# Four engine queues of a two-layer transformer take the same pieces in other orders

**Trace summary.** One profiled execution on the slowest core, in us unless ns is written; L12 is line 12 of the kernel. 1 busy time (PEld: TensorE's weight loads), 2 busy tenths in 40 slices (PEclk: granted clock), 3 DMA queues, 4 the chain that ended last, 5 costly groups with the idle time before them and its releaser, 6 DMA issues.

```text
span 261.6 us, 5540 instructions; the slowest of 8 cores (258.1 to 261.6 us)
## 1 busy us (share of the span) xinstructions
PE 238.5 (91%) x1886; PEld 198.6 (76%) x1886; DVE 199.2 (76%) x661; ACT 148.1 (57%) x378; POOL 50.8 (19%) x82
## 2 busy tenths in 40 slices
PE   0999589999999879999999999997999999999995
PEld 0388457766778546899989988975666778999995
DVE  3568896999999997266768776547499699989842
ACT  1223747896898597863429842486746753452520
POOL 1244544475688320002000000000000000000000
PEclk9997959999999999999999999999999999999999
DMA  6996055002021599322000110070133000000000
GB/s 118 295 232 228 3 160 192 3 0 81 4 84 30 150 319 313 144 68 108 0 0 3 31 33 0 0 318 5 43 75 129 1 3 0 0 4 0 23 1 20
DMA packets 5937, 21.06 MB, mean 81 GB/s; under 512 B 1485, under 2 KB 2870, under 8 KB 5014
## 3 DMA queue, kind: packets, MB, share of 16 engines
q1 hardware_dynamic: 4686, 10.99, 15.0%
q0 software_dynamic: 864, 9.24, 10.1%
q10 hardware_dynamic: 360, 0.49, 0.7%
HBM read 19.53 MB, written 0.26 MB: 76 GB/s over the span
## 4 chain that ended last, share of the span: by engine, by line
PE 58%; DVE 24%; issue 7%; ACT 7%; DMA 2%; POOL 0%; ACTq 0%; DVEq 0%
PE bank L642 10%; DVE probs L1291 7%; PE bank L475 7%; PE bank L480 6%; PE bank L477 6%; PE bank L476 6%; DVE nmax L1283 5%; PE bank L846 4%; PE bank L703 3%; PE bank L734 3%; PE bank L748 2%; DVE rope_area L1229 2%; PE bank L492 2%; DMA aT_area<-in_lora_b 2%; PE bank L586 2%
## 5 line engine op out<-in xcount | busy, mean ns | idle before, releaser
L1007 ACT ACTIVATE h_area<-bank,b 128x256 f32<-128x256 f32 x64 | 25.3, 479 | 24.4 <-PE bank L642 15.4
L968 ACT ACTIVATE probs<-bank,nmax 128x256 f32<-128x256 f32 x64 | 29.8, 476 | 10.5 <-DVE nmax L1283 10.5
L1291 DVE TENSOR_SCALAR probs<-probs,rsums 128x256 f32<-128x256 f32 x64 | 31.6, 535 | 1.1
L642 PE MATMUL bank<-w,h_area 128*128 128x128 f32 x256 | 32.4, 278 | 0.0
L642 PEld LDWEIGHTS bank<-w,h_area 128*128 128x128 f32 x256 | 30.1, 192 | 1.1 <-issue 0.4
L1042 ACT ACTIVATE k_area<-bank,b 128x256 f32<-128x256 f32 x34 | 15.8, 474 | 22.2 <-PE bank L477 19.5
L475 PE MATMUL bank<-xT_l,w_h 128*128 128x256 f32 x88 | 26.6, 302 | 0.2
L477 PE MATMUL bank<-xT_h,w_h 128*128 128x256 f32 x88 | 25.4, 289 | 0.0
L480 PE MATMUL bank<-ident,probs 128*128 128x128 f32 x128 | 20.5, 291 | 4.4 <-DVE probs L1291 3.3
L480 PEld LDWEIGHTS bank<-ident,probs 128*128 128x128 f32 x128 | 14.3, 145 | 9.5 <-DVE probs L1291 5.9
L1283 DVE TENSOR_REDUCE nmax<-bank 128x2 f32<-128x512 f32 x32 | 21.3, 679 | 0.0
(11 more groups left out here) (208 smaller groups left out, 557.0 us busy)
## 6 DMA issues: line engine op xcount, KB each, us to landing
stage<-in_w SPq DMA_DIRECT2D x4, 544.0 KB, 4.9
w_h<-in_w POOLq DMA_DIRECT2D x1, 2176.0 KB, 17.7
stage<-in_w SPq DMA_DIRECT2D x4, 512.0 KB, 6.8
w<-in_w SPq DMA_DIRECT2D x1, 2048.0 KB, 15.3
w_0h<-in_w POOLq DMA_DIRECT2D x1, 2048.0 KB, 10.2
w_0l<-in_zeros POOLq DMA_DIRECT2D x1, 2048.0 KB, 10.1
wqkv<-in_zeros POOLq DMA_DIRECT2D x1, 1536.0 KB, 16.5
w<-in_w SPq DMA_DIRECT2D x1, 1088.0 KB, 12.2
```

Source lines behind the costliest of these rows:

```text
L642: mm = pe.matmul(bank[4 + ee % 2][:, t * D:(t + 1) * D], hT[:, (ee % 2) * 4 + c, t * P:(t + 1) * P], w2_0[:, 4 * (ee % E0) + c, :], start= ...
L968: act.activation(prob[:, i % 4, t, :], s_bank(i)[:, t * S:(t + 1) * S], ACT.Exp, bias=nmax[:, i % 4, t:t + 1], accum_out=psums[:, i % 4, t ...
L1007: act.activation(hT[:, c % 8, :], bank[n % 2][:, c % 2 * S:(c % 2 + 1) * S], ACT.Gelu, bias=b1_0[:, c % C0:c % C0 + 1]).then_inc(hid0_read ...
L1291: dve.tensor_scalar(prob[:, i % 4, t, :], prob[:, i % 4, t, :], rsums[:, i % 4, t:t + 1], None, ALU.mult).then_inc(prob_ready, 1)
```

**Timings so far.**

| engine | busy us | share of span | instructions |
|---|---|---|---|
| TensorE matmul (PE) | 238.5 | 91% | 1886 |
| TensorE weight load (PEld) | 198.6 | 76% | 1886 |
| VectorE (DVE) | 199.2 | 76% | 661 |
| ScalarE (ACT) | 148.1 | 57% | 378 |
| GpSimd (POOL) | 50.8 | 19% | 82 |

**Task.**

```python
x = x + attn0(layernorm(x))   # 16 heads of 64, 4 key/value heads, LoRA, rotary
x = x + ffn0(layernorm(x))    # 8 experts of 512, gelu, top 2, language router
x = x + attn1(layernorm(x))   # 16 heads of 8
x = x + ffn1(layernorm(x))    # 32 experts of 64, silu gate, top 4, and a shared one
```

**Change tried.** Only the four strings change. Each names the same pieces equally often, and every instruction, wait and buffer stays. The start and the end of the two longest, and the start of the others, are:

```diff
 TENSOR_ORDER = (
-    "foldw*3 xT0 roped*4 foldo values foldo roped scores roped scores roped scores turnp*2 xT0 scores turnp outs "
-    "roped turnp*2 roped outs scores roped turnp*2 roped scores turnp roped outs turnp values scores turnp outs "
...
-    "up1*3 spread1 up1*2 down1*4 cw1 up1 spread1 up1*2 spread1 up1*2 spread1 up1*2 spread1 up1*2 spread1 up1 "
-    "down1*3 spread1 down1*2 spread1 down1 spread1 down1*2")
+    "foldw xT0 foldw*2 roped*4 foldo values roped*2 scores*2 roped foldo scores turnp xT0 turnp*2 roped scores "
+    "roped outs turnp*2 roped outs roped scores turnp*2 roped scores*2 turnp values outs roped turnp*2 outs roped "
...
+    "spread1 down1*3 spread1 up1*3 spread1 up1*2 spread1 up1*2 down1*3 up1*3 down1 cw1 up1 spread1 up1*2 spread1 "
+    "down1*2 spread1 up1*2 spread1 up1*2 spread1 down1 spread1 up1*2 spread1 down1*3 spread1 down1*2")
 SCALAR_ORDER = (
-    "highw*3 high values high*3 highw high exps*3 high exps high probT*2 exps probT pair exps probT*2 high exps "
...
+    "highw*3 high*2 values highw high*2 exps*4 probT high probT high probT exps*2 probT pair high exps*2 pair "
...
 VECTOR_ORDER = (
-    "side0*8 side1 side0 sumw side0 side1 side0 sumw side0 loww side0 side1 side0 side1 sumw side1 spin side1 "
-    "spin sum spin foldo spin lowk sum foldo low spin side1 sumw max spin side1 max side1 max side1 max side1*2 "
...
-    "side1*3 end1 side1 spread1 up1*2 spread1 up1*2 spread1 up1*2 spread1 up1*4 spread1*4 end1")
+    "side0*12 side1*2 sumw side0 sumw loww side0 sumw side1 sumw side1 spin*3 sum*2 spin side1*3 lowk spin side1 "
+    "low foldo spin max*4 side1 spin side1 scale side1 scale side1 scale side1*2 max foldo spin lowk max scale*2 "
...
+    "spread1 up1*2 spread1*2 up1*2 spread1 up1*2 spread1*2 up1*2 end1 spread1 up1 spread1 end1")
 POOL_ORDER = (
-    "loww*2 sum*2 low*2 sum loww low sum*2 load0 low sum low sum low sum low sum*2 low low1*3 sum low1 low sum "
...
+    "loww*2 load0 sum*2 low loww sum low*2 sum*4 low*3 sum low low1 sum*2 low1*5 low sum*2 low1 low sum*2 low "
...
```

More of the change, by code:

```diff
@@ L75 @@
 TENSOR_ORDER = (
-    "foldw*3 xT0 roped*4 foldo values foldo roped scores roped scores roped scores turnp*2 xT0 scores turnp outs "
-    "roped turnp*2 roped outs scores roped turnp*2 roped scores turnp roped outs turnp values scores turnp outs "
-    "roped turnp scores roped turnp*2 scores roped turnp outs roped scores turnp*2 outs roped scores turnp*2 outs "
-    "roped scores turnp*2 roped outs roped scores outs turnp project0 turnp scores turnp project0 outs turnp "
-    "scores turnp outs turnp scores outs turnp*2 outs turnp turn2 turnp outs logits0 up0 turnp*2 up0 outs up0*2 "
[10 rows of a table removed]
@@ L92 @@
-SCALAR_ORDER = (
-    "highw*3 high values high*3 highw high exps*3 high exps high probT*2 exps probT pair exps probT*2 high exps "
-    "pair high exps probT*2 high exps probT exps high pair probT high exps values exps probT pair exps probT exps "
-    "high probT exps high exps pair probT*2 exps high exps pair probT*2 high exps*2 pair high probT*2 exps*2 high "
-    "exps pair probT*2 high pair exps probT high exps probT exps*2 pair probT*2 exps*2 pair probT*2 exps pair "
[4 rows of a table removed]
-VECTOR_ORDER = (
-    "side0*8 side1 side0 sumw side0 side1 side0 sumw side0 loww side0 side1 side0 side1 sumw side1 spin side1 "
-    "spin sum spin foldo spin lowk sum foldo low spin side1 sumw max spin side1 max side1 max side1 max side1*2 "
-    "scale spin scale*2 side1 max side1 scale max scale spin max lowk spin scale max scale spin max scale spin "
-    "max scale spin max scale max lowk scale max*2 spin scale*2 spin max scale max spin scale max scale spin "
-    "max*2 scale*2 spin max*2 scale*2 spin max*2 spin lowk scale spin max scale max scale max scale*2 max*2 scale "
[10 rows of a table removed]
+    "foldw xT0 foldw*2 roped*4 foldo values roped*2 scores*2 roped foldo scores turnp xT0 turnp*2 roped scores "
@@ new lines @@
+    "roped outs turnp*2 roped outs roped scores turnp*2 roped scores*2 turnp values outs roped turnp*2 outs roped "
+    "scores turnp outs turnp*2 roped scores roped turnp*2 outs roped scores outs roped turnp*2 roped scores outs "
[11 rows of a table added]
+SCALAR_ORDER = (
+    "highw*3 high*2 values highw high*2 exps*4 probT high probT high probT exps*2 probT pair high exps*2 pair "
+    "high*2 probT exps*2 probT high probT values high probT pair exps*3 probT pair probT exps probT high probT*2 "
+    "exps*2 high*2 pair exps probT pair probT exps high*2 pair probT*2 exps*2 high probT pair exps*2 high probT*3 "
+    "exps*3 pair high probT exps probT high pair exps*2 probT pair probT exps pair probT exps probT*2 pair exps "
[4 rows of a table added]
@@ new lines @@
+VECTOR_ORDER = (
+    "side0*12 side1*2 sumw side0 sumw loww side0 sumw side1 sumw side1 spin*3 sum*2 spin side1*3 lowk spin side1 "
+    "low foldo spin max*4 side1 spin side1 scale side1 scale side1 scale side1*2 max foldo spin lowk max scale*2 "
+    "spin max*2 spin scale*2 spin max*2 scale*3 spin max*4 spin scale spin scale*2 lowk scale max*2 spin scale "
+    "spin max*2 spin scale*2 max spin lowk max spin scale*2 max*2 scale*2 spin max*4 scale*4 side0*6 max*4 "
+    "side0*2 scale side0 scale side0 scale side0 max side0 scale side0 max scale side0*2 scale side0*4 scale "
[9 rows of a table added]
@@ L119 @@
 POOL_ORDER = (
-    "loww*2 sum*2 low*2 sum loww low sum*2 load0 low sum low sum low sum low sum*2 low low1*3 sum low1 low sum "
-    "low1 low sum*2 low low1*2 sum low1*2 low sum low1*2 low sum*2 low low1 low low1*5")
+    "loww*2 load0 sum*2 low loww sum low*2 sum*4 low*3 sum low low1 sum*2 low1*5 low sum*2 low1 low sum*2 low "
+    "low1 low low1*2 sum low sum*2 low low1*4 low sum low1*3 low")
 def pieces_of(order):
```

**Predicted.** The prediction took TensorE to bound most of the program, with VectorE also loaded between 20 and 45 us. Its sum was 262.8 - 1.0 (split of x) - 1.6 (gaps) + 1.2 (new waits) = 261.4 us, range 257.2 to 265.0.

**Effect.** Change in run time: -3.2%.

The kernel with the new orders took 254.55 us (median of four runs, 253.26 to 255.1), the kernel before 263.06 us: a ratio of 0.968, 95% interval 0.965 to 0.9705. The forecast was 261.4 us, 257.2 to 265.0. The profiled execution took 253.26 us.

A forecast was written before the change was run, and what follows sets the result against it.

The forecast's parts named there:

- The ceiling was taken from TensorE's idle time: From 20 us on, listed stages leave TensorE idle 8.1 us; a fifth, 1.6 us, was counted as gained.
- An earlier split of x gives 1.0 us: At the start, the split of x is ready when the folds end; the first projection's 1.0 us wait goes.
- New head-of-line waits cost 1.2 us: New orders also make new head-of-line waits, in attention above all; 1.2 us was added for them.
- The rival of the prediction, stalls in attention: TensorE pieces ahead of their input stall attention's chain; eight stalls of 0.5 us give 266.5 us; slower by over 2%: 0.07.
- The clock was named and then priced at nothing: Only idle time and the clock can change; mean granted clock 0.80 from 20 to 45 us; no term given.
- Behind attention the gaps give little: TensorE's gaps in later listed stages, 1.9 and 2.1 us, mostly short; a fifth of all listed gaps counted as gained.
- The tail stays: At the end, TensorE's last matmuls run unbroken to 258.8 us; the sum and store behind them stay, gaining little.

The follow-up runs named there:

- the new start alone: Kernel before, with only TensorE transposing x after the first weight fold and VectorE finishing the first norm before the weight sums: 262.46 us beside 263.32.
- the late part of the new orders behind the old early part: Old orders up to some 35 us (VectorE to its seventh rotary product and third normalising step), new orders behind: 261.4 us beside 264.07 before.
- the early part alone: All four engines on the new orders up to some 31 us, the kernel before's orders behind that: 261.16 us beside 264.07.

**Why the prediction was wrong.**

The main cause of the 3.2% is that the first attention stage got shorter: the last step there that normalises the softmax starts at 91.7 us instead of 98.3 (mean of the cores), 6.6 us of the 9.3 by which the mean span fell. VectorE bounds that stage (busy for 24.0 and 24.5 us of two stretches of 25), and three things act on it:

- The new order of the first 31 us. Given alone, it brings the step to 93.8 us, 4.5 us sooner. Between cores with a full clock up to there it is 2.3 us (95.7 to 93.4).
- Steps of VectorE that are held while a GpSimd instruction runs: 0.35 us free, up to 1.8 held. What they exceed 0.35 us by is 11.8 us before and 3.6 after on core 0. With every order of the kernel before kept and GpSimd's largest share of those instructions made tiny, it fell to 7.0 us, the step came 2.9 us sooner, and the kernel took 259.7 us instead of 263.3. Early order and removed holds together took 255.6 us, 3.0% less than before, almost the full change.
- TensorE's clock. Before, most cores spent 10.2 us of this stage at the lower level; with the new orders 0 to 6.8 us. Between one core of each kernel with a full clock (before, until 1.8 us ahead of the step) the gain there is 5.0 us (95.7 to 90.7), so an estimate of the clock's share is 6.6 - 5.0 = 1.6 us.

The other 2.7 us of the mean span come behind this stage; without a lower clock there it got 2.3 us shorter (160.6 to 158.3).

Point by point:

- **The ceiling was taken from TensorE's idle time: wrong, and this is the step that failed.** The prediction added up 8.1 us of TensorE's gaps in three stretches from 20 us on, counted a fifth, and held everything else to be fixed work. It left out the two stretches of the first attention, in which VectorE was all but full, and part of that was waiting in disguise: its normalising steps took 535 ns in the mean where the shortest took 333. The page of before had the 535, and the view of the tile the 333. A change of order alone took 8.3 us out of VectorE's busy time. The term was 1.6 us; the mean span fell by 9.3 us with the start in it.
- **An earlier split of x gives 1.0 us: half right.** TensorE's wait of 1.0 us for it went. With the new start alone the split began 2.5 us sooner, and the kernel gained 0.9 us (262.46 beside 263.32). But little of it is left at the end of attention (98.2 beside 98.3 us). With the denser order of the rotary pieces, scores and maxima right behind it, 4.5 us were left there; that denser order without the new start was not run.
- **New head-of-line waits cost 1.2 us: none shows in the whole, but parts of it have them.** With the late part of the new orders behind the old early part the held time fell to 4.0 us, yet the last normalising step came at 98.9 us, no sooner than before, since VectorE waited instead. GpSimd's new order alone made the kernel 1.6% slower, with ScalarE waiting 9.2 us for its sums (1.6 before) and a lower clock. The rival of the prediction, stalls in attention, is thus real for parts of the change. Its price does not add up: eight stalls of 0.5 us are 4.0 us, which on 262.8 gives 266.8 and on the forecast 265.4, not 266.5; all three lie above the range that was given.
- **The clock was named and then priced at nothing: wrong.** TensorE ran at its lower level for some 10 us in nearly every core before (mean clock 0.980), and with the new orders for 0 to 7 us (0.986 to 1.000). Before, the core with a full clock reached the last normalising step at 95.7 us, six with 10.2 us at the lower level at 97.6 to 100.9. With the early part alone, one core at a mean of 0.57 from 92 to 100 us did 38 matmuls where another did 67, and ended at 258.0 instead of 253.7 us. Why the new orders have less of the lower level was not isolated.
- **Behind attention the gaps give little: too low.** A fifth of the 4.0 us of gaps that the prediction saw there is 0.8 us; the rest of the program got 2.3 us shorter (160.6 to 158.3), by the late orders.
- **The tail stays: right.** From the last matmul to the end of the span it took 2.8 us before and 2.7 after.
- **The range:** its low end, 257.2 us, let no more than 5.6 us go, since it was built on the TensorE ceiling.

What stays open: how the 4.5 us of the early part divide between denser work, holds of the norm's small steps, and the clock, beyond the one comparison of cores above. The longest such small step (one number a partition) took 1,255 ns before and 222 after, and all 48 of them 10.0 and 8.3 us, so holds may have some share there too.

**What to carry to other kernels.**

Before a busy engine is taken for fixed work, lay the mean of each of its groups beside the shortest of the same shape; where they part, look at what another engine had in flight at the start of the long ones. In a kernel with VectorE and GpSimd both loaded, the order decides which VectorE instructions stand under GpSimd's: put those that read PSUM there, and those that stay in SBUF elsewhere. Time that a better order frees is kept only if the next engine has work ready at once, so orders of several engines are judged together: one engine's new order alone made this kernel 1.6% slower. Compare cores with the same clock before a gain is put down to the order.

**What the runs showed of the hardware.**

- In the kernel before, a normalising step (128x256, SBUF to SBUF) took 0.35 us free and 0.70 us in the mean when it started inside a GpSimd instruction (34 of 64 on core 0). Of the 25 long ones, 24 ended 0.14 to 0.16 us behind the end of a GpSimd instruction. A maximum from PSUM took 0.68 us either way, and a product of PSUM and SBUF 0.69.
- One step took 1.7 us in the kernel before (93.28 to 95.01 us) beside a run of GpSimd that issued a transfer and then did six fills of 0.17 to 0.33 us, and ended 0.15 us behind the last of them; with the new orders one took 1.8 us (82.63 to 84.47) beside the same run. The hold lasted over several GpSimd instructions in a row.
- A lower TensorE clock had a price by place: at 92 to 100 us, with TensorE full, it set a core back by about 3 us between the last normalising step and the end (163.5 us on one core of the kernel with the early part alone, 160.5 on another). 10.2 us of it between 20 and 40 us, early in the first attention, which VectorE bounds, cost about 3 us by the end of that stage (99.0 us in the mean of six cores, 95.7 on one with a full clock). Whether a core had it differed between cores of the same run.
